# Waits between scatters, and ranks one tile sooner, in the shared stage of a mixture-of-experts kernel

### What does this kernel compute?

```python
scores = softmax(xt @ Wg.T)                     # 2048 x 16
gidx = top_k(scores.reshape(T, 4, 4).max(-1), 2)[1]   # 2 of 4 groups
topi = top_k(masked, 4)[1]                      # 4 experts in them
weights = take_along_axis(scores, topi, axis=1)
h = silu(einsum('td,eid->eti', xt, W1)) * einsum('td,eid->eti', xt, W3)
y = einsum('etd,te->td', einsum('eti,edi->etd', h, W2), combine)
z = silu(xt @ Ws1.T) * (xt @ Ws3.T) @ Ws2.T     # the shared expert
x = x + y + z
```

### What was edited?

Ahead of each of units 8 to 11, and of no other, GpSimd waits until all scatters issued so far have landed. Batch 2 gets its marks ahead of the second shared tile's product on VectorE, and its slots ahead of the third's; on TensorE its ranks are computed ahead of the third up tile instead of behind it.

```diff
             for u in range(UNITS - ROUTE0 - TB, UNITS):
+                if 2 * TB <= u < 3 * TB:
+                    pool.wait_ge(scattered, 16 * TOPK * u)
                 scatter(u, range(TOPK))
...
             choices(2)
+            marks(2)
             hidden_shared(1)
-            marks(2)
             places(2)
-            hidden_shared(2)
             slot_of_expert(2)
             slots(2)
+            hidden_shared(2)
             less_max(3)
...
             transpose_xn(UNITS - 1)
+            ranks(2)
             up_shared(2)
             router(UNITS - 1)
-            ranks(2)
             up_shared(3)
```

### Where does the old version spend its time?

How to read it: one execution, slowest core, us unless ns; L and a number is a source line. 1 busy time by engine, 2 the same in 40 slices (tenths; PEclk the granted TensorE clock), 3 DMA queues, 4 the chain that set the end, 5 groups by cost and what they waited for, 6 DMA issues and landing times.

```text
span 425.1 us, 9264 instructions
## 1 busy us (share of the span) xinstructions
PE 396.3 (93%) x2157; PEld 295.3 (69%) x2158; DVE 233.2 (55%) x596; ACT 177.4 (42%) x543; POOL 197.6 (46%) x247
## 2 busy tenths in 40 slices
PE   6999999989999999199889999999999999999992
PEld 6788888877787464065567777777777777777771
DVE  3675779888886444318523444444444444434872
ACT  5347575646443540101113343333434343446661
POOL 3254323357786657457002343344334333446773
PEclk9999999999999999699999999999999999999998
DMA  7955645548779984244323433343443443377777
GB/s 257 361 187 175 227 159 199 208 156 294 256 276 359 330 298 164 77 168 167 111 76 93 125 125 125 126 132 119 129 133 121 129 134 120 120 259 262 249 216 277
DMA packets 45914, 79.69 MB, mean 187 GB/s; under 512 B 6144, under 2 KB 35168, under 8 KB 43840
## 3 DMA queue, kind: packets, MB, share of 16 engines
q1 hardware_dynamic: 39024, 59.57, 43.3%
q0 software_dynamic: 6864, 19.80, 11.9%
HBM read 54.95 MB, written 24.40 MB: 187 GB/s over the span
## 4 chain that ended last, share of the span: by engine, by line
PE 75%; issue 5%; DVE 5%; another core or an unknown queue 4%; DMA 3%; POOL 2%; SPq 2%; ACT 2%; POOLq 1%; DVEq 0%; ACTq 0%
PE heads L1212 21%; PE bank L1269 15%; PE heads L1120 9%; PE heads L1247 7%; PE heads L1122 5%; PE bank L1259 4%; PE bank L1235 4%; PE heads L1222 4%; PE bank L1134 3%; DMA toep<-toep_in 2%; DVE kv L688 2%; PE bank L1145 1%; DVE prod L717 1%; PE bank L1161 1%
## 5 line engine op out<-in xcount | busy, mean ns | idle before, releaser
L657 POOL DMA_INDIRECT y_scratch<-toep,dest_i x64 | 61.7, 963 | 119.0 <-DVE dest_i L993 114.5
L1212 PE MATMUL heads<-w,toep 128*128 x316 | 106.8, 460 | 1.6 <-ACT toep L467 1.1
L1269 PE MATMUL bank<-w,toep 88*128 x316 | 81.2, 379 | 0.0
L1120 PE MATMUL heads<-toep,kv 128*128 128x256 f32 x256 | 77.9, 386 | 3.5 <-DVE kv L688 1.2
L599 POOL DMA_INDIRECT rows_scratch<-rows,slot_i x64 | 63.9, 998 | 27.3 <-issue 19.6
L1212 PEld LDWEIGHTS heads<-w,toep 128*128 128x128 f32 x316 | 53.6, 190 | 19.0 <-issue 2.3
L473 ACT ACTIVATE toep<-heads 128x176 f32<-128x176 f32 x79 | 25.1, 318 | 78.0 <-PE heads L1212 74.9
L1269 PEld LDWEIGHTS bank<-w,toep 88*128 88x128 f32 x316 | 53.8, 190 | 4.7
L1122 PEld LDWEIGHTS heads<-toep,kv 128*128 128x128 f32 x256 | 48.6, 190 | 6.6
L717 DVE TENSOR_TENSOR prod<-heads,ctx_rep 128x1024 f32<-128x1024 f32 x32 | 39.0, 1218 | 23.4 <-PE bank L1134 20.3
L1122 PE MATMUL heads<-toep,kv 128*128 128x128 f32 x256 | 49.2, 274 | 0.0
(11 more groups left out here) (152 smaller groups left out, 488.3 us busy)
## 6 DMA issues: line engine op xcount, KB each, us to landing
ctx_rep<-ctxr_in SPq DMA_DIRECT2D x16, 1024.0 KB
toep<-rows_scratch SPq DMA_DIRECT2D x65, 144.0 KB
w<-w_in SPq DMA_DIRECT2D x16, 352.0 KB
w<-w_in SPq DMA_DIRECT2D x16, 176.0 KB
rows_scratch<-pad_row SPq DMA_DIRECT2D x17, 144.0 KB
ctx_tr<-ctxt_in SPq DMA_DIRECT2D x16, 128.0 KB
toep<-toep_in SPq DMA_DIRECT2D x4, 512.0 KB, 7.1
ctx_n<-ctx_in SPq DMA_DIRECT2D x16, 128.0 KB
```

Source lines behind the costliest of these rows:

```text
L657: pool.indirect_dma_start(y_d, bass.IndirectOffsetOnAxis(ap=dest.bitcast(U32), axis=0), y_sb[b], None).then_inc(y_sent[b], 16)
L1120: nc.tensor.matmul(y_ps[par][:, i, :], kv[:, q, 0, h * P:(h + 1) * P], toep[:, q * HH + h, :], start=True, stop=False)
L1212: last = nc.tensor.matmul(up_ps[p], x_tr[p][:, blk, :], w13[:, bass.ds(e, 1), blk, :].rearrange("p a n -> p (a n)"), start=blk == 0, stop= ...
L1269: last = nc.tensor.matmul(dn_ps[p], hid_tr[p][:, c, :], w2[:, bass.ds(e, 1), c, :].rearrange("p a n -> p (a n)"), start=c == 0, stop=c == 1)
```

### How long did it take before?

| | before |
|---|---|
| median of three runs | 426.89 us (426.61 to 427.19) |
| the profiled execution | 426.89 us, span 425.1 us |
| TensorE busy | 396.3 us (93% of the span) |
| VectorE busy | 233.2 us (55%) |
| ScalarE busy | 177.4 us (42%) |
| GpSimd busy | 197.6 us (46%) |
| 64 scatters (`scatter`, line 599) | 63.9 us, 998 ns each |
| mean granted TensorE clock | 0.984 |

### Did it help?

The edit saved 1.2% of the run time.

The kernel with the change takes 422.34 us (median of 10 runs, 418.33 to 425.39) against 426.85 us before (median of 10, 424.95 to 427.69): a ratio of 0.9883, with a 95% interval of 0.9848 to 0.9918, so it is faster by 1.2%; the medians differ by 4.5 us (1.1%). The ratios in this document are formed from each kernel's fast executions alone, so they can differ from the quotient of the medians.

A forecast was written before the change was run, and what follows sets the result against it. TensorE was taken to set the pace in the shared stage, losing time in a hole under the scatters. The sum was 426.9 - 5 + 1 = 422.9; predicted 423.0 us, 8 times in 10 between 417.5 and 428.5.

The forecast's parts named there:

- the run of scatters: Shared stage: TensorE's 10.26 us without work lies under 16 scatters, one each 1.27 us; gaps in that run close it.
- The mechanism: Shared stage, seventh up tile: TensorE's code comes late behind outstanding scatters; not bandwidth, as DMA is only 0.09 busy.
- Sooner slots: GpSimd, units 8 to 11: slots come sooner, so these scatters start from some 153 us and run to 181.
- The price of the waits: GpSimd, units 8 to 11: 2 us a gap, so about 28 us instead of 20; last scatters issued at 203 to 205.
- How much reaches the end: End of shared stage: TensorE through 8 to 10 us sooner, but gathers wait for all scatters, so about 5 us remain.
- a cooling clock: In the new wait before the gathers: with ranks ahead of the third up tile, it takes back 1 us.
- The danger on the other side: Hole not from outstanding scatters, or gaps of 3 to 4 us: routed stage 2 us later, 429; slower by over 0.2%: 0.24.

### Why was the prediction right, and where its reasons were not?

- **The time.** Forecast were 423.0 us, in 417.5 to 428.5, and faster; measured 422.34. The main cause is the four waits on GpSimd. Before, 16 scatters (units 8 to 11) followed each other 0.30 us apart for 20 us, and TensorE had a hole of 10.26 us under them. With the waits put in alone, and nothing moved, that hole is gone and the kernel takes 421.04 us against 427.54 (ratio 0.9853, 0.9818 to 0.9887). With the new order of ranks and slots alone a hole of 9.56 us stays and the ratio is 1.0006 (0.9988 to 1.0025). The prediction named the run of scatters as the cause of the hole, and that was right.
- **The mechanism was not.** It took TensorE's code to come late behind outstanding scatters. Between 163 and 178 us no packet of the instruction queues ran in the trace of before, yet TensorE's signals came through, 6 to 11 us late. Nor must all scatters have landed: with pauses of 1.5 to 3.7 us at the same places the hole is closed too, although scatters were still under way at two of them. And with one wait for all landings ahead of unit 10, the 8 scatters behind it brought a new hole of 6.16 us. What the runs show is that long runs of scatters, with 0.30 us between two, hold up what TensorE signals to the others, and that breaks of 1.5 us and more every four end it; breaks of 0.9 us left three holes of 7.9 us together. What in the chip is shared there no run shows. Nor is the making of scatters told apart from their writing: some late signals came 1.8 to 2.9 us behind the end of a run's last making, about when its data has landed, others in the middle of a run. Each trace is of one execution.
- **Sooner slots were none.** The prediction had the slots of batch 2 come sooner, as the ranks are multiplied one tile sooner. They are, by 2.7 us (146.43 instead of 149.17), but VectorE takes them at 152.53 instead of 152.62: under the run of 8 scatters of units 6 and 7 this signal is late as well. So this half of the change brings nothing.
- **The price of the waits was about right.** The forecast had 2 us for each, 8 together. The profile has them at 5.32, 3.89, 1.77 and 1.78 us, but 3 us of the first went by before in waiting for slots, and 0.30 us of each in any case: units 8 to 11 are made by 182.74, against 174.36 before, 8.4 us later (forecast: to 181). The last scatter starts at 205.61, against a forecast of 203 to 205.
- **How much reaches the end.** Forecast was that TensorE would be through 8 to 10 us sooner, that the gathers wait for all scatters, so that about 5 us are kept, and that about 1 is lost to a cooling clock and to the ranks. With the waits alone TensorE begins its last work of the stage 12.3 us sooner (203.33 instead of 215.61), the scatters do come last, and it stands for 5.66 us until rows are gathered. In the profiled execution of the whole change it is only 6.6 us sooner (208.98): at the seventh up tile it is already 1.8 us behind the kernel with the waits alone (167.31 against 165.48), and the run of 12 scatters that is left unbroken delays its signals anew. And there it is the padding that comes last, not the scatters: SyncE issues it over 36.66 us instead of 30.01, and the first gather is 1.77 us sooner (211.21 instead of 212.98). Before, TensorE didn't wait for that gather; now it stands for 2.47 us, and its first routed work begins 4.0 us sooner (213.36 instead of 217.36). The clock takes most of that back: it is at its lower level, 1.2 GHz, when the routed stage begins after the idle time, so four products take 2.71 us instead of 1.45, and from the first routed work to the end it is 210.9 us instead of 207.7. That is 3.2 us, not 1, and the profiled execution gains only 0.8 us of span. The executions with a clock of 0.99 or more gain 5 to 8.5 us against the median before, so the median gain of 4.5 us is a mixture of both. How the larger gains are made up no trace shows. That the sum of 5 less 1 came so near the median is in part luck.
- **The danger on the other side** was seen: more waiting delays the end. The forecast had 429 for a last scatter that lands at 213 to 215. With the wait ahead of all of units 8 to 15 the last one was made by 210.5; no hole was left in TensorE's shared stage, but it stood for 7.70 us ahead of the first routed tile and the kernel took 427.17 us (ratio 1.0009, 0.9986 to 1.0033).

### What carries over to other kernels?

An engine that waits on "remote" with its producer's work long on record may be held up, not starved of work: look at what another engine does without a break at that time, here a run of 16 indirect DMAs, and break the run to see whether the hold goes. Set the idle time against the usual one: of ScalarE's 8.10 us only about 2.7 were lateness. A break costs its own length on the chain that it delays, so put it where that chain has slack: four waits gained 4.5 us and eight gained nothing, because the next stage waits for the last scatter. Ask of every trace anew what the next stage waits for last: with the four waits alone it was the scatters, in the whole change the padding. And when a hole is closed, look at what the engine then waits for: here the clock was at its lower level behind 2.5 to 7.7 us of idle time, and in the profiled execution 3.2 of the 4.0 us won went there.

### What was not expected of the hardware?

- Indirect DMAs made back to back on GpSimd (0.96 us each, 0.30 us between) went with signals of TensorE taken 6 to 11 us late by ScalarE and VectorE, while the DMA engines were 0.26 busy (163 to 178 us). Broken every four by 1.5 us or more they did not, in the profiles of four kernels.
- It isn't regular. After the four waits the same run of 12 scatters made ScalarE about 2.7 us late in one kernel and not at all in another (the waits alone); behind short pauses it was about 9.4 us.
- SyncE is slower at such times too. Its 16 padding writes were issued over 36.66 us in the profile of the whole change, over 38.97 us with short pauses at four places, where ScalarE was 9.4 us late, and over 27.27 us with the waits alone, where no hold came in that stretch. In the chain of waits of the whole change its longer pieces from 182.21 to 194.31 all last 0.66 to 0.71 us, or twice that; from 195.20 to 202.70 none is longer than 0.57. Two of the same line (start, duration), the first while GpSimd made a run of 4, the second in its run of 12:

```profile
173.68 0.53 SPq L336
...
182.91 0.71 SPq L336
```
